# Running the last tiles of one stage and the first tiles of the next in one program block, with three row maxima moved to the turn into the attention

## The chip, the cores and the metric

The kernel runs on one core of a Trainium2 chip. The metric is the device time of one execution in microseconds, given as the median of several executions. PE is the matrix engine (TensorE), PEld its weight loads, DVE is VectorE, ACT is ScalarE, POOL is GpSimd, and SP is the engine whose queue issues nearly all transfers. Each engine works through its own instructions strictly in the order in which they are written and waits for the others on semaphores.

## The reference

An input x of 2 x 1024 rows with 512 columns goes through six steps, each preceded by a layer norm over the 512 columns and added back to x. All is float32.

```python
x = x + 0.5 * lora_ffn(layernorm(x))        # base 512x512, router over 8 experts, top 2, rank 16
x = x + sparse(layernorm(x))                # 512x512, whole 32x32 blocks masked out
x = x + 0.5 * lora_ffn(layernorm(x))
x = x + 0.5 * (layernorm(x) @ w.T)          # w = wscale * sign(weight) + wbias
x = x + attention(layernorm(x))             # q, k, v, o: 512x512; 32 heads of 16; rotary; causal
x = x + 0.5 * (layernorm(x) @ w.T)
```

The attention has 1024 queries and 1024 keys in each of the 2 batches, a causal mask, and a softmax whose row maximum is subtracted before the exponential.

## The kernel before

The rows of x are 16 tiles of 128 rows, and x stays on the chip throughout. Three functions run one after the other, each with its own semaphores, PSUM banks and block of five engine programs.

**`ffn_stages`** does the first four steps. Its loops run over T = 0 to 63, 16 tiles for each step; T = 48 to 63 are the fourth step (`BIN_FFN`). For tile T, PE turns the normalised tile T + 2 (`transpose_x`, 4 transposes) and does 12 matmuls of 512 columns (`project`: float32 is split into a high and a low part, 3 matmuls for each of 4 chunks). ACT rounds the turned tile to its high part (`round_x`) and normalises tile T + 3. DVE takes the statistics of tile T + 4, forms the low part of tile T + 1 (`rest_of_x`), and adds the product of tile T - 1 to x (`add_to_x`). POOL turns variances into inverse deviations.

**`qkv_and_attention`** has two phases. In the projection, over N = 0 to 15, PE turns tile N + 4 (`turn`), projects v for tile N (`project_v`, 12 matmuls) and a quarter of q or k for four tiles (`project_pair`, 24 matmuls). DVE multiplies the result by the rotary tables (`multiply`), POOL adds (`rotate`, `low_part`), and ACT and DVE cut the result in three bfloat16 parts (`high_and_middle`, `rest_of`). SP stores these parts (`store`) and later loads them back as rows of a group of 4 heads (`load`). Before its N loop each engine has a start-up in which tiles 0 to 3 are normalised, turned and split one after the other.

Then come 16 groups of 4 heads (`attend`). The maximum of each row of scores is taken a group ahead. A maximum unit is a matmul of up to 512 keys into one of three PSUM banks, the ring (PE, `max_unit`), and a reduction (DVE, `maximum`). A group has 48 of them, in the list `UNITS`. When all are done, DVE negates the maxima and cuts them in three parts (`negate_step`, 4 steps), PE turns these (`turn_max`), DVE copies them out (`take_turned`), and SP writes them into the query rows (`load_max`), so that a score matmul already subtracts the maximum. The 48 scores of a group go through three banks of their own to ACT, which takes the exponential; then follow the value matmuls (`value`).

The maxima of group 0 are woven into N = 12 to 15 of the projection. Group 0 itself carries all 48 maxima of group 1, the turn of group 1, and the first 24 of group 2. Each later group carries the second 24 of the next group and the first 24 of the one after that. `woven` writes the order of PE's instructions in a group by a small clock of its own: it takes the next ring unit or the next score, whichever it reckons free first.

## Time and profile before

| | |
|---|---|
| Median of 3 executions | 1073.28 us (1071.82 to 1073.52) |
| The profiled execution: its time | 1070.41 us |
| The profiled execution: its span | 1068.2 us |
| PE busy | 1020.4 us (96%) |
| DVE busy | 762.5 us (71%) |
| ACT busy | 564.8 us (53%) |
| POOL busy | 280.7 us (26%) |
| Mean granted clock of PE | 0.979 of full speed |

The span runs from the first to the last instruction; 2.2 us of the execution lie around it. In time the program reads: the first four steps up to 292.5 us, the projection up to about 458 us, the attention up to 957 us, and the last two steps after that. Rows of the timeline have the start in us, the duration, the engine, the line, the operation, what it writes and reads, and in brackets how long the engine was idle before and what released it.

### The profile page before, as it was taken

What the parts mean: (1) busy time and instruction counts of PE and PEld (TensorE: products, weight loads), DVE (VectorE), ACT (ScalarE), POOL (GpSimd) and SP (SyncE); (2) the same over time, 40 slices, a digit from 0 to 9 for tenths busy, and PEclk for the clock granted to TensorE, in tenths of its full rate; (3) what the DMA queues carried; (4) which work ended last, traced back from release to release, by engine and by line L of the source; (5) the groups of instructions that cost most, each with busy time, mean ns of one, the idle gap of its engine ahead of it and who ended that gap; (6) DMA issues with size and microseconds to landing.
All of it is one profiled execution on the core that took longest, in us unless ns stands there. A gap on an engine that the chain in (4) does not pass through costs nothing. (4 is left out here: it accounts for less than half of the span.)

```text
span 1068.2 us, 19077 instructions
## 1 busy us (share of the span) xinstructions
PE 1020.4 (96%) x6350; PEld 636.9 (60%) x6350; DVE 762.5 (71%) x2284; ACT 564.8 (53%) x1185; POOL 280.7 (26%) x509
## 2 busy tenths in 40 slices
PE   5999999999969999969999999999999999989998
PEld 4888778887758887523444444434444444338886
DVE  4777557766457667978888988888889888413564
ACT  3544454443213333244677777667776777772342
POOL 2554895443136664540000000000000000000131
PEclk8999999999979999988999999999999999999999
DMA  8501000000012345554354443334444430000012
GB/s 264 217 2 78 2 1 1 2 2 1 1 40 66 95 113 136 125 107 96 77 82 60 62 56 44 44 42 61 61 61 61 61 51 14 2 1 1 1 69 89
DMA packets 46604, 62.61 MB, mean 59 GB/s; under 512 B 12200, under 2 KB 24872, under 8 KB 46000
## 3 DMA queue, kind: packets, MB, share of 16 engines
q1 hardware_dynamic: 44736, 60.79, 27.7%
q8 instruction: 49, 0.80, 0.4%
q10 hardware_dynamic: 1776, 0.66, 0.3%
q14 instruction: 43, 0.35, 0.1%
HBM read 42.16 MB, written 18.87 MB: 57 GB/s over the span
## 5 line engine op out<-in xcount | busy, mean ns | idle before, releaser
L1461 ACT ACTIVATE att_probs<-att_bank 128x512 f32<-128x512 f32 (+3 forms) x768 | 326.4, 497 | 144.8 <-PE att_bank L1351 133.6
L1591 DVE CUSTOM_DVE_ANT_0 att_bank<-att_bank,att_behind 128x128 f32<-128x128 f32 (+3 forms) x512 | 247.1, 501 | 31.4 <-PE att_bank L1317 30.4
L1347 PE MATMUL att_bank<-att_q_rows,att_k_rows 99*128 99x512 bf16 (+3 forms) x768 | 224.7, 331 | 10.3 <-DMA att_q_rows<-att_neg_turned 5.7
L1317 PE MATMUL att_bank<-att_k_rows,att_q_rows 96*128 96x512 bf16 (+3 forms) x768 | 224.3, 334 | 4.8 <-DVE att_part_max L1591 3.1
L1595 DVE TENSOR_REDUCE att_part_max<-att_bank 128x1 f32<-128x512 f32 x256 | 175.8, 687 | 10.5 <-PE att_bank L1317 8.8
L1365 PE MATMUL att_bank<-att_probs,att_v_rows 128*32 128x512 f32 (+3 forms) x1536 | 160.4, 497 | 0.0
L1317 PEld LDWEIGHTS att_bank<-att_k_rows,att_q_rows 96*128 96x128 bf16 x768 | 65.8, 98 | 154.7 <-DVE att_part_max L1591 77.5
L1347 PEld LDWEIGHTS att_bank<-att_q_rows,att_k_rows 99*128 99x128 bf16 x768 | 73.6, 98 | 80.1 <-ACT att_probs L1461 45.2
L303 PE MATMUL ffn_y_bank<-w_hi,ffn_xt_lo 128*128 128x512 f32 x256 | 109.4, 427 | 2.2 <-DVE x L537 0.9
L1351 PE MATMUL att_bank<-att_ident_b,att_causal 128*128 128x128 bf16 x512 | 108.0, 220 | 0.0
L304 PE MATMUL ffn_y_bank<-w_lo,ffn_xt_hi 128*128 128x512 f32 x256 | 101.6, 397 | 0.0
L305 PE MATMUL ffn_y_bank<-w_hi,ffn_xt_hi 128*128 128x512 f32 x256 | 101.2, 395 | 0.0
L1512 POOL COPY att_v_rows<-v_then_o 128x512 f32<-128x512 f32 x16 | 9.8, 614 | 347.6 <-PE att_bank L1365 347.5
L537 DVE SCALAR_TENSOR_TENSOR x<-ffn_y_bank,x 128x512 f32<-128x512 f32 x64 | 43.7, 683 | 51.1 <-POOL x L475 32.8
L1591 DVE DVE_READ_ACCUMULATOR2_ANT att_part_max<- 128x1 f32 x512 | 72.3, 141 | 0.0
L1351 PEld LDWEIGHTS att_bank<-att_ident_b,att_causal 128*128 128x128 bf16 x512 | 50.3, 98 | 25.7 <-issue 0.8
L502 DVE TENSOR_TENSOR ffn_xt_lo<-ffn_xt_bank,ffn_xt_hi 128x512 fp32r<-128x512 f32 x64 | 44.2, 691 | 28.1 <-ACT ffn_xt_hi L374 26.6
L374 ACT CAST ffn_xt_hi<-ffn_xt_bank 128x512 fp32r<-128x512 f32 x64 | 37.8, 591 | 47.7 <-PE ffn_y_bank L305 47.7
L888 DVE TENSOR_TENSOR end_xt_lo<-end_xt_bank,end_xt_hi 128x512 fp32r<-128x512 f32 x32 | 22.1, 692 | 53.9 <-ACT end_xt_hi L782 53.9
L381 ACT ACTIVATE ffn_xn<-x,ffn_shift,ffn_rstd 128x512 f32<-128x512 f32 x64 | 51.9, 811 | 13.0 <-POOL ffn_shift L440 13.0
L487 DVE BATCH_NORM_STATS2 ffn_stats<-x 128x6 f32<-128x512 f32 x64 | 43.9, 687 | 19.3 <-DMA x<-in_L_attn_data 12.6
L1365 PEld LDWEIGHTS att_bank<-att_probs,att_v_rows 128*32 128x32 f32 x1536 | 30.2, 108 | 46.1 <-ACT att_probs L1461 29.9
(166 smaller groups left out, 1766.5 us busy)
## 6 DMA issues: line engine op xcount, KB each, us to landing
att_q_rows<-q_parts SPq DMA_DIRECT2D x96, 128.0 KB, 4.3
att_k_rows<-k_parts SPq DMA_DIRECT2D x96, 128.0 KB, 7.4
q_parts<-att_parts SPq DMA_DIRECT2D x48, 128.0 KB, 2.4
k_parts<-att_parts SPq DMA_DIRECT2D x48, 128.0 KB, 2.4
x<-in_L_attn_data SPq DMA_DIRECT2D x4, 1024.0 KB, 12.8
out<-x SPq DMA_DIRECT2D x16, 256.0 KB, 2.1
raw<-in_L_ffn_W_base SPq DMA_DIRECT2D x1, 1024.0 KB, 7.9
raw_mask<-in_L_attn_mask SPq DMA_DIRECT2D x1, 1024.0 KB, 8.0
```

The costliest lines, as they stand in the source:

```text
L303: nc.tensor.matmul(y_bank[p][:], xt_lo[p][:, c, :], g.w_hi[k][:, c, :], start=(c == 0), stop=False)
L304: nc.tensor.matmul(y_bank[p][:], xt_hi[p][:, c, :], g.w_lo[k][:, c, :], start=False, stop=False)
L305: last = nc.tensor.matmul(y_bank[p][:], xt_hi[p][:, c, :], g.w_hi[k][:, c, :], start=False, stop=(c == KC - 1 and not lora(T)))
L381: nc.scalar.activation(xn[p][:], g.x[:, T % TILES, :], ACT.Identity, bias=shift[p][:], scale=rstd[p][:]).then_inc(xn_ready, 1)
L502: nc.vector.tensor_tensor(xt_lo[p][:], xt_bank[p][:], xt_hi[p][:].bitcast(F32), ALU.subtract).then_inc(lo_ready, 1)
L1317: nc.tensor.matmul(bank[:, 0:w], q_rows[buf][0:ROWS, h, i * P:(i + 1) * P], k_rows[buf][0:ROWS, h, half * D:half * D + w], start=True, sto ...
L1347: last = nc.tensor.matmul(bank[:, 0:z - a], k_rows[buf][0:ROWS + 3, h, j * P:(j + 1) * P], q_rows[buf][0:ROWS + 3, h, a:z], start=True, st ...
L1351: last = nc.tensor.matmul(bank[:, 0:P], causal[:], ident_b[:], start=False, stop=True)
L1365: last = nc.tensor.matmul(o_bank[half][32 * h:32 * h + 32, a - half * D:z - half * D], v_rows[buf][:, j, h, :], probs[j % 2][:, h, a:z], s ...
L1461: nc.scalar.activation(probs[j % 2][:, h, a:z], scores[n % NBANK][:, 0:z - a], ACT.Exp, scale=float(HD) ** -0.5).then_inc(exped, 1)
L1591: nc.vector.tensor_tensor_reduce(out=bank[:, 0:w], in0=bank[:, 0:w], in1=behind[:, D - w:D], scale=1.0, scalar=NEG, op0=ALU.add, op1=ALU.m ...
L1595: nc.vector.tensor_reduce(part_max[:, h, i, half:half + 1], bank[:, 0:w], AX.X, ALU.max).then_inc(ring_done, 1)
```

## The change

The functions get one shared set of 8 PSUM banks, and `ffn_stages` no longer opens a block. It returns five functions, one for each engine, of which four yield after each tile T. `qkv_and_attention` runs them inside its own block and puts the work of its start-up between the tiles:

```diff
+        def ahead(T, first):
+            N = (T - first) // 2
+            return N if T >= first and (T - first) % 2 == 0 else None
+        SUMMED, SCALED, TURNED, ROUNDED, SPLIT = 53, 54, 55, 56, 57
...
-            for N in range(SUPER):
-                turn(N)
+            for T in before.tensor(pe):
+                N = ahead(T, TURNED)
+                if N is not None and N < SUPER:
+                    turn(N)
+            pe.wait_ge(g.qkv_lo_ready, 3 * KC)
             for N in range(TILES):
-                if N + SUPER < TILES:
-                    turn(N + SUPER)
...
                 for m, _ in enumerate(itertools.chain(project_v(N), project_pair(N))):
+                    if m == TURN_IN and N + SUPER < TILES:
+                        turn(N + SUPER)
...
-            ones_below(0)
-            for N in range(AHEAD):
-                inverse_deviation(N)
+            pool.wait_ge(rstd_ready, AHEAD)
+            ones_below(0)
```

`TURN_IN` is 3. `ones_below(0)` fills 3 rows of `k_rows` with ones on POOL. ACT rounds the attention's tiles at T = 56, 58, 60, 62; DVE takes their statistics at T = 53 to 63 (odd), normalises at T = 54 to 62 (even) and splits at T = 57 to 63 (odd). The tables cos and sin are loaded as soon as the third step is done. `statistics` now waits until its tile of x is finished.

The first place is the end of the first four steps on PE. Before (L305 is the last matmul of `project`, L1280 is `turn`, L1289 the first matmul of `project_v`):

```order
L305 MATMUL ffn_y_bank<-w_hi,ffn_xt_hi 128x512
L106 UNCONDITIONAL_BRANCH
L1274 UNCONDITIONAL_BRANCH
L1280 MATMUL att_bank<-identity,att_xn_4451 128x128 x4
L1280 MATMUL att_bank<-identity,att_xn_4452 128x128 x4
L1280 MATMUL att_bank<-identity,att_xn_4451 128x128 x4
L1280 MATMUL att_bank<-identity,att_xn_4452 128x128 x4
L1280 MATMUL att_bank<-identity,att_xn_4451 128x128 x4
L1289 MATMUL att_bank<-w_hi_v,att_xt_lo_4447 128x512
```

Now, behind the last matmul of the fourth step (L297 is that matmul's line, L1304 to L1306 are `project_v`, L1293 is `turn`):

```order
L297 MATMUL bank<-w_hi,ffn_xt_hi 128x512
L1304 MATMUL bank<-w_hi_v,att_xt_lo_51 128x512
L1305 MATMUL bank<-w_lo_v,att_xt_hi_49 128x512
L1306 MATMUL bank<-w_hi_v,att_xt_hi_49 128x512
L1304 MATMUL bank<-w_hi_v,att_xt_lo_51 128x512
L1293 MATMUL bank<-identity,att_xn_53 128x128 x4
L1305 MATMUL bank<-w_lo_v,att_xt_hi_49 128x512
```

Of the five turns that stood ahead of the first v projection, the fifth now stands inside it, and the other four stand behind the matmuls of tiles T = 55, 57, 59 and 61.

On DVE, one of these odd tiles now reads so (T = 57; L479, L494, L484 and L529 are the fourth step's own statistics, split, aggregate and addition; L1585, L1589 and L1600 are the attention's statistics, aggregate and split):

```order
L479 BN_STATS ffn_stats<-x 128x6
L494 TENSOR_TENSOR ffn_xt_lo<-bank,ffn_xt_hi 128x512
L484 BN_AGGR ffn_mean_var<-ffn_stats 128x2
L529 SCALAR_TENSOR_TENSOR x<-bank,x 128x512
L1585 BN_STATS att_stats_89<-x 128x6
L1589 BN_AGGR att_mean_var_93<-att_stats_89 128x2
L1600 TENSOR_TENSOR att_xt_lo_51<-bank,att_xt_hi_49 128x4x128
```

The last three rows are what has come to such a tile.

The second part of the change is at the turn of group 0:

```diff
+        EARLY = 3
+        FIRST_SCORE = 2500
...
-                        main_at = exp_done[what[1] - NBANK] + LATENCY if what[1] >= NBANK else 0.0
+                        main_at = exp_done[what[1] - NBANK] + LATENCY if what[1] >= NBANK else FIRST_SCORE * is_first(G)
...
-                        turn_max(0, NU, ring[NU % NBANK], 1)
+                        pe.wait_ge(rows_loaded[1], LOADS)
+                        for k in range(EARLY):
+                            max_unit(UNITS[k], 0, NU + k, ring[(NU + k) % NBANK], 1)
+                        turn_max(0, NU + EARLY, ring[(NU + EARLY) % NBANK], 1)
...
-                    if G == 0 and n == 12:
+                    if G == 0 and n == 6:
                         rest_of(LAST)
```

The planner of group 0 now holds the first score back by 2500 of its ns. On ACT, `high_and_middle` of the last tile is cut in two: its high part stands ahead of the first exponential, its middle part stays behind the twelfth.

The second place is PE at that turn. Before (L1306 and L1307 are `project_pair`, L1324 is `turn_max`, L1347 and L1351 are a score and its causal mask, L1317 are maximum units of group 1):

```order
L1306 MATMUL att_bank<-att_xt_lo_4448,w_hi_k 128x512
L1324 MATMUL att_bank<-att_ident_b,att_neg_parts 96x128
L1307 MATMUL att_bank<-att_xt_hi_4446,w_hi_k 128x512
L1347 MATMUL att_bank<-att_q_rows_4457,att_k_rows_4460 128x512
L1351 MATMUL att_bank<-att_ident_b,att_causal 128x128
L1317 MATMUL att_bank<-att_k_rows_4461,att_q_rows_4458 128x128
L1317 MATMUL att_bank<-att_k_rows_4461,att_q_rows_4458 128x256
```

Now (L1332 are maximum units of group 1, L1339 is `turn_max`, L1322 the last of `project_pair`, L1362 and L1366 the first score and its mask):

```order
L1332 MATMUL bank<-att_k_rows_65,att_q_rows_62 128x128
L1332 MATMUL bank<-att_k_rows_65,att_q_rows_62 128x256
L1332 MATMUL bank<-att_k_rows_65,att_q_rows_62 128x384
L1339 MATMUL bank<-att_ident_b,att_neg_parts 96x128
L1322 MATMUL bank<-att_xt_hi_50,w_hi_k 128x512
L1332 MATMUL bank<-att_k_rows_65,att_q_rows_62 128x512 x2
L1332 MATMUL bank<-att_k_rows_65,att_q_rows_62 128x128
L1332 MATMUL bank<-att_k_rows_65,att_q_rows_62 128x512
L1332 MATMUL bank<-att_k_rows_65,att_q_rows_62 128x256
L1332 MATMUL bank<-att_k_rows_65,att_q_rows_62 128x512
L1362 MATMUL bank<-att_q_rows_61,att_k_rows_64 128x512
L1366 MATMUL bank<-att_ident_b,att_causal 128x128
```

Three maximum units stand ahead of the turn and six more ahead of the first score. At the other end of group 0 there are 15 maximum units behind the group's last score, where there were 21.

The third place is DVE at the same point, now (L1636, L1637, L1640, L1643 and L1646 are the negation, L1625 a maximum in two rows, L1650 is `take_turned`):

```order
L1636 TENSOR_REDUCE att_row_max<-att_part_max 128x32
L1637 TENSOR_SCALAR att_neg_parts<-att_row_max 128x32
L1625 ISA bank,att_part_max<-bank,att_behind 128x128
L1625 ISA att_part_max 128x1
L1640 SCALAR_TENSOR_TENSOR att_neg_rest<-att_row_max,att_neg_parts 128x32
L1625 ISA bank,att_part_max<-bank,att_behind 128x256
L1625 ISA att_part_max 128x1
L1643 CAST att_neg_parts<-att_neg_rest 128x32
L1625 ISA bank,att_part_max<-bank,att_behind 128x384
L1625 ISA att_part_max 128x1
L1646 TENSOR_TENSOR att_neg_parts<-att_neg_rest,att_neg_parts 128x32
L1650 COPY att_neg_turned<-bank 96x128
```

Before, the five rows of the negation stood one behind the other with nothing between them, and `multiply` of the last tile followed the copy as it does now.

## Rows read from the trace of the kernel before

**Rows 1.** The page, part 1: busy time, share of the span, instructions

```profile
PE 1020.4 (96%) x6350; PEld 636.9 (60%) x6350; DVE 762.5 (71%) x2284; ACT 564.8 (53%) x1185; POOL 280.7 (26%) x509
```

**Rows 2.** Timeline from the last matmul of step four to the first projections

```profile
292.13 0.39 PE L305 MATMUL ffn_y_bank<-w_hi,ffn_xt_hi 128*128 128x512 f32 x1
...
293.72 3.51 POOL L1503 MEMSET att_k_rows<- 3x4096 bf16 x1
...
298.23 0.55 DVE L1560 TENSOR_SCALAR att_xn<-x,att_mean_var,att_rstd 128x512 f32<-128x512 f32 x1 [3.18 <-POOL att_rstd L1488]
...
298.83 1.11 PE L1280 MATMUL att_bank<-identity,att_xn 128*128 128x128 f32 x4 [6.32 <-DVE att_xn L1560]
...
307.00 0.78 PE L1289 MATMUL att_bank<-w_hi_v,att_xt_lo 128*128 128x512 f32 x1
...
311.33 0.40 PE L1305 MATMUL att_bank<-att_xt_hi,w_lo_q 128*128 128x512 f32 x1
```

**Rows 3.** Stretch: its length, PE, PEld, DVE, ACT, POOL busy, PEclk, DMA share, GB/s

```profile
300.00:304.00 4.00, 2.23 (x8) 1.43 (x8) 3.83 (x9) 1.47 (x3) 1.49 (x4) 0.50 0.00 0
```

**Rows 4.** Timeline of PE: a turn between matmuls of the projection

```profile
334.04 0.60 PE L1280 MATMUL att_bank<-identity,att_xn 128*128 128x128 f32 x4
...
334.71 0.40 PE L1290 MATMUL att_bank<-w_lo_v,att_xt_hi 128*128 128x512 f32 x1
334.94 0.40 PE L1291 MATMUL att_bank<-w_hi_v,att_xt_hi 128*128 128x512 f32 x1
```

**Rows 5.** Timeline of DVE: one tile of step four

```profile
255.37 0.69 DVE L502 TENSOR_TENSOR ffn_xt_lo<-ffn_xt_bank,ffn_xt_hi 128x512 fp32r<-128x512 f32 x1 [1.28 <-ACT ffn_xt_hi L374]
...
256.64 0.68 DVE L487 BATCH_NORM_STATS2 ffn_stats<-x 128x6 f32<-128x512 f32 x1
258.60 0.69 DVE L502 TENSOR_TENSOR ffn_xt_lo<-ffn_xt_bank,ffn_xt_hi 128x512 fp32r<-128x512 f32 x1 [1.28 <-ACT ffn_xt_hi L374]
```

**Rows 6.** Line L1560 (DVE normalises): ns shortest/median/longest, first and last start

```profile
L1560 DVE TENSOR_SCALAR att_xn<-x,att_mean_var,att_rstd x16: 538/1012/1021, 298.2 to 397.2; 128x512 f32<-128x512 f32 x16
```

**Rows 7.** Timeline of all engines at the turn of group 0

```profile
455.03 1.76 DVE L1603 TENSOR_SCALAR att_neg_parts<-att_row_max 128x32 bf16<-128x32 f32 x1
456.78 3.76 SPq L1229 DMA_DIRECT2D k_parts<-att_parts  x6
457.56 0.23 PE L1324 MATMUL att_bank<-att_ident_b,att_neg_parts 128*96 128x128 bf16 x1 [2.27 <-issue]
457.82 0.22 DVE L1616 COPY att_neg_turned<-att_bank 96x128 bf16<-96x128 bf16 x1 [0.37 <-PE att_bank L1324]
459.91 0.68 DVE L1583 TENSOR_TENSOR att_prod<-att_bank,att_cos 128x512 f32<-128x512 f32 x1
460.58 0.86 SPq L1242 DMA_DIRECT2D att_q_rows<-att_neg_turned  x1
461.89 1.26 POOL L1500 TENSOR_TENSOR att_prod<-att_prod 128x512 f32<-128x512 f32 x1
463.74 0.61 PE L1347 MATMUL att_bank<-att_q_rows,att_k_rows 99*128 99x512 bf16 x1 [5.67 <-DMA att_q_rows<-att_neg_turned]
464.49 0.60 ACT L1461 ACTIVATE att_probs<-att_bank 128x512 f32<-128x512 f32 x1 [9.94 <-PE att_bank L1351]
464.60 0.30 DVE L1591 CUSTOM_DVE_ANT_0 att_bank<-att_bank,att_behind 128x128 f32<-128x128 f32 x1 [4.00 <-PE att_bank L1317]
```

**Rows 8.** Timeline inside group 0: the last tile's parts on ACT and DVE

```profile
471.47 1.12 ACT L1433 CAST att_parts<-att_prod 128x1024 bf16<-128x1024 f32 x1
472.63 1.23 DVE L1572 TENSOR_TENSOR att_prod<-att_prod,att_parts 128x1024 f32<-128x1024 f32 x1 [1.04 <-ACT att_parts L1433]
474.84 0.48 ACT L1461 ACTIVATE att_probs<-att_bank 128x384 f32<-128x384 f32 x1
```

**Rows 9.** Stretches, columns as in rows 3: all of group 0, and its end

```profile
463.74:507.25 43.51, 39.53 (x249) 14.73 (x250) 37.27 (x125) 23.01 (x52) 7.46 (x6) 0.89 0.56 100
497.39:507.25 9.86, 7.85 (x22) 2.09 (x23) 9.59 (x33) 0.59 (x1) 0.61 (x1) 0.70 0.83 116
```

149 lines of the change are left out of this document (89 added, 60 removed).

## The prediction

> **What bounds the kernel now.** I read the page first: PE is busy for 96% of the span [rows 1], so time can only come out of the few stretches in which PE stands still or crawls. A list of PE's waits then showed where they are, and three places matter here. The timeline around each of them comes next.
>
> The first is the seam between the first four steps and the projection. PE's last matmul of step four starts at 292.13, and steady matmuls start 0.23 us apart (334.71 to 334.94) [rows 4], so its slot ends at 292.36. The first v matmul starts at 307.00 and the first `project_pair` matmul at 311.33 [rows 2]. Between 292.36 and 307.00 PE does five turns and nothing else: 14.64 us. The reader is to see a chain, one engine at a time: POOL first fills rows with ones (293.72, for 3.51 us), only then gives the first inverse deviation, for which DVE had been idle 3.18 us, and only then can PE turn, after 6.32 us of idleness [rows 2]. It also pays for the pause afterwards: the granted clock is 0.50 there, the lower of the two levels, 1.2 GHz [rows 3], and the 12 v matmuls take 311.33 - 307.00 = 4.33 us where 12 x 0.23 = 2.8 us is the steady price.
>
> The second is the turn of group 0. PE is idle 2.27 us for the negated maxima, then 5.67 us until SP's transfer of them has landed, at 463.74; DVE is idle 4.00 us until 464.60 [rows 7]. What gates the transfer is not the copy on DVE (457.82, 0.22 us long) but SP's queue: six stores stand ahead of it from 456.78 for 3.76 us, and it is issued at 460.58 [rows 7].
>
> The third is the end of group 0, where only maxima are left: 497.39 to 507.25 is 9.86 us with DVE busy for 9.59 of them [rows 9]. Over the whole group DVE is busy 37.27 of 43.51 us [rows 9]. So this group, which has 72 maxima where later ones have 48, ends when DVE is through, and DVE work that is done before 463.74 shortens it.
>
> **Part one, the seam.** The work of the start-up is not removed, it is laid beside step four. PE: four turns go between its tiles. A turn between matmuls costs 334.71 - 334.04 = 0.67 us less one matmul slot of 0.23, so 0.44 us [rows 4]; four are 1.76 us, which PE now pays in full. The v projection then follows at 292.36 + 1.76 = 294.12, if nothing waits. It holds the fifth turn: 2.80 + 0.44 us, so the first `project_pair` matmul comes at 297.36 in place of 311.33. **Gain 13.97 us**, of which 1.5 us is the clock that no longer falls. From there on the projection has the same work in the same order but for the turns, which stand three matmuls later than before.
>
> What hides the rest: DVE. A tile of step four lasts 258.60 - 255.37 = 3.23 us and has DVE idle for 1.28 us of it [rows 5]. An odd tile gets statistics (0.68 us as in step four [rows 5]), an aggregate for which I take 0.15, and from T = 57 a split like L502, of which one starts 0.6 to 0.7 us before the next thing: together 1.5 us. An even tile gets a normalisation, 0.54 to 1.02 us [rows 6]. Two tiles with one turn last 6.46 + 0.44 = 6.90 us and leave 2.56 + 0.44 = 3.0 us, into which 2.0 to 2.5 us have to go. It fits, and DVE may run some tenths late inside an odd tile: its split `rest_of_x` ends at about 256.0 for a tile whose matmuls start when the next 3.23 us are nearly over, some 2 us later. From T = 60 on the step's own statistics have ended and there is more room. Without that cover the eleven extras would cost up to 6 x 0.83 + 5 x 1.02 + 4 x 0.69 = 12.8 us, nearly all of the gain.
>
> A rule of the Trainium skill speaks to the two ends of the normalisation. The row shows the same instruction at 0.54 us (the first, with POOL quiet) and 1.01 in the median [rows 6]. "SBUF — State Buffer", section "SBUF: two separate sides", says that a DVE operation in a two-port mode and a GpSimd operation lock one another out for the whole instruction. By that rule the long value holds wherever POOL computes deviations, and an even tile's 1.02 us leaves 0.5 us of the 3.0; without it the short value leaves 1.0 us. The sum is 13.97 by both; the second rival below, which has 0.10, would have 0.05 by the short value.
>
> POOL: two small operations per tile; it has nothing else to do there. The filling with ones now lies behind its last deviation and ahead of tile 6, whose turn comes two N later, each N being 36 x 0.23 + 0.44 = 8.7 us of PE. ACT: one rounding of 0.6 us in every second tile, beside two operations of 1.3 us. SP: the tables are loaded while step four runs. The v projection of tile 0 writes the bank of T = 62 and waits for its addition, which is done by then. Taken: 0 for all of these; bound: one late link costs PE 0.3 to 1 us once.
>
> **Part two, the turn.** I keep the old clock, as if the seam had not moved. On DVE three maxima of 128, 256 and 384 columns now stand between the four steps of the negation. At the group's end a maximum costs DVE 9.86 / 21 = 0.47 us [rows 9]; three are 1.4 us at most, less at these widths; I take 1.2 (bounds 0.8 and 1.4). The copy moves from 457.82 to about 459.0, and is still ahead of SP's 460.58: the transfer lands at 463.74 as before. `multiply`, queued behind it, ends at 459.91 + 0.6 + 1.2 = 461.7.
>
> PE now has six further maxima ahead of the first score. Three fit in the ring at once; the sixth needs the third to be reduced, 461.7 + 3 x 0.47 = 463.1, and so the first score is ready to go at about 463.4, a little ahead of the transfer. DVE does the six from 461.7 to 461.7 + 2.8 = 464.5, where before it was idle.
>
> ACT has the high part of the last tile ahead of its first exponential. It waits for POOL's rotation, 461.89 + 1.26 + 1.2 = 464.35 [rows 7], and takes 1.12 [rows 8]: the first exponential starts at 465.5 where it was 464.49 [rows 7]. Loss 1.0 us on ACT; but in the middle of the group ACT lost 474.84 - 471.47 = 3.37 us to both parts and to DVE between them [rows 8], and now only the middle part, about 1.1. DVE does the rest of that tile behind its six maxima: idle from 464.5 to 465.5, then 1.14, to 466.6.
>
> At 466.6 DVE had finished three of the group's maxima before. Now nine are done, and the rest as well (1.14 us, with a wait of 1.04 ahead of it [rows 8]). Six maxima and this are 2.8 + 1.14 + 1.04 = **5.0 us ahead**. A second way to count: the tail behind the last score shrinks from 21 to 15 maxima, 6 x 0.47 = 2.8, and the scores end earlier by ACT's 3.37 - 1.1 - 1.0 = 1.3, at most 2.3 if the late start is made good: 4.1 to 5.1. I take **4.6 us**. Bounds: 0 if the waits come back elsewhere in the group, and at the top 43.51 - 37.27 = 6.2, as much as all of DVE's idleness in the group [rows 9].
>
> **Sum:** 14.0 + 4.6 = 18.6 us. The span goes from 1068.2 to 1049.6, the profiled time from 1070.41 to 1051.8. The median of the runs shown is 2.9 us above the profiled one; taken from it, 1073.28 - 18.6 = 1054.7.
>
> **Rivals.** *The turn gives nothing (chance 0.14).* If `multiply` ends later than I have it by more than 0.3 us, the six maxima hold the first score back, and the late first exponential adds 1.0; DVE's waits then return further on. For it: the margin is small, PE's order is fixed, and the ring has three banks. Against: a score held back by some tenths leaves DVE at work, and DVE ends the group. With a gain of 0 to 1.5 left: 1057.8 to 1059.3, say 1058.7.
>
> *DVE becomes the bound of the last tiles of step four (0.10).* For it: room of 0.5 us in two tiles. If each pair of tiles ran 1 us over, PE would lose about 5 us in the stretch: 1059.7. With the whole 12.8 us exposed it would be 1067.5.
>
> *The change doesn't do what it says (0.01).* Some engine's queue holds the v projection until its start-up is through all the same. Against: the order shows turns inside step four. Only the turn's gain would be left: 1068.7.
>
> *Slower than before (0.02).* A turn now stands in the middle of a v accumulation, and PE waits there with the projection behind it. The first eligible is tile 4, so twelve turns. DVE normalises a tile one N earlier. DVE would have to be late by most of an N of 8.7 us before PE waits at all, and 18.6 / 12 = 1.55 us of waiting at each turn decides; at 2 us each it is 24 us, 1073.28 - 18.6 + 24 = 1078.7. Nothing in the projection's new order is that long.
>
> **How the numbers follow.** The main case, both parts as worked out, has 0.73, and its own range is 1051.5 to 1057: 18.6 with 6.2 at the top and 3 at the bottom of part two, and 1 us of a late link, and as much again between medians. That leaves 0.27 to the rivals. The range of 1051 to 1060 takes in the first two. 0.2% is 2.1 us, about what a measurement of this kernel can tell from no change; faster 0.96, same 0.015, slower 0.025.
>
> **What would show it.** Right for part one: PE without a pause between step four and the first v projection, no stretch at clock 0.50 there, and no PE wait from T = 53 to 63. Right for part two: the transfer of the maxima issued straight behind the six stores, six maxima ahead of the first score, DVE's 4.00 us gone, and fewer than 8 us of maxima alone at the group's end. Wrong: a wait of PE on `rest_of_x` near T = 57, a first score later than the landing of the maxima, or a group 0 of still 43 us.

## The result, and the profile after

The changed kernel takes 1049.84 us in the median of four executions (1048.17 to 1050.71), the kernel before 1072.96 us on the same chip (1071.82 to 1073.52). The ratio is 0.9782, with a 95% interval of 0.9767 to 0.9798: 23.1 us faster. The forecast was 1054.7 us with a range of 1051 to 1060. The direction was right; the size was 4.9 us short, and the measured time lies below the range.

The profiled execution of the changed kernel took 1050.71 us, its span is 1048.8 us. Against the profiled execution of before that is 19.7 us, close to the 18.6 us of the sum. So there are two things to explain: 1.1 us between the sum and the pair of traces, and 3.4 us between the pair of traces and the medians.

The page of the changed kernel, part 1, answers to [rows 1]. PE does the same 6350 matmuls in 3.5 us less:

```profile
PE 1016.9 (97%) x6350; PEld 635.7 (61%) x6350; DVE 763.5 (73%) x2284; ACT 564.6 (54%) x1185; POOL 280.5 (27%) x509
```

The timeline of the changed kernel at the seam, which answers to [rows 2] (L297 ends step four, L1304 begins v, L1320 is the first of `project_pair`, L1530 fills with ones, L1594 normalises):

```profile
290.44 0.54 DVE L1594 TENSOR_SCALAR att_xn<-x,att_mean_var,att_rstd 128x512 f32<-128x512 f32 x1
...
294.16 0.39 PE L297 MATMUL bank<-w_hi,ffn_xt_hi 128*128 128x512 f32 x1
294.26 3.51 POOL L1530 MEMSET att_k_rows<- 3x4096 bf16 x1
294.39 0.39 PE L1304 MATMUL bank<-w_hi_v,att_xt_lo 128*128 128x512 f32 x1
...
295.92 2.13 DVE L1594 TENSOR_SCALAR att_xn<-x,att_mean_var,att_rstd 128x512 f32<-128x512 f32 x1
...
297.59 0.40 PE L1320 MATMUL bank<-att_xt_hi,w_lo_q 128*128 128x512 f32 x1
```

The v projection follows 0.23 us behind the last matmul of step four, and the first matmul of `project_pair` starts at 297.59 where it stood at 311.33 [rows 2]: 13.74 us earlier. The windows of the changed kernel (columns as in [rows 3]) show the clock there, and then group 0 and its end, which answer to [rows 9]:

```profile
294.00:298.00 4.00, 4.00 (x21) 3.31 (x20) 3.37 (x4) 0.80 (x2) 3.70 (x2) 1.00 0.00 0
450.11:487.69 37.58, 36.15 (x240) 14.15 (x241) 33.62 (x113) 23.49 (x52) 8.28 (x9) 0.91 0.62 110
480.16:487.69 7.53, 6.13 (x36) 1.88 (x34) 7.53 (x27) 1.17 (x4) 0.61 (x1) 0.85 0.90 124
```

The granted clock is 1.00 at the seam where it was 0.50 [rows 3]. Group 0 lasts 37.58 us where it lasted 43.51 [rows 9], 5.93 us less. The window of its end starts at the last score. Before, that score stood a little ahead of the stretch in [rows 9], in the timeline of PE:

```profile
496.29 0.23 PE L1347 MATMUL att_bank<-att_q_rows,att_k_rows 99*128 99x128 bf16 x1
```

So the tail behind the last score went from 507.25 - 496.29 = 10.96 us to 7.53. The timeline of the turn and of what follows it answers to [rows 7, 8] (L1637 is the first cut of the negation, L1339 the turn, L1650 the copy, L1332 a maximum, L1362 a score, L1454 the high part, L1606 the rest):

```profile
441.31 1.77 DVE L1637 TENSOR_SCALAR att_neg_parts<-att_row_max 128x32 bf16<-128x32 f32 x1
...
443.07 3.77 SPq L1241 DMA_DIRECT2D k_parts<-att_parts  x6
...
444.45 0.34 PE L1339 MATMUL bank<-att_ident_b,att_neg_parts 128*96 128x128 bf16 x1 [2.53 <-DVE att_neg_parts L1646]
444.83 0.22 DVE L1650 COPY att_neg_turned<-bank 96x128 bf16<-96x128 bf16 x1 [0.43 <-PE bank L1339]
446.89 0.86 SPq L1254 DMA_DIRECT2D att_q_rows<-att_neg_turned  x1
447.77 0.69 DVE L1625 CUSTOM_DVE_ANT_0 bank<-bank,att_behind 128x512 f32<-128x512 f32 x1
448.57 1.42 PE L1332 MATMUL bank<-att_k_rows,att_q_rows 96*128 96x512 bf16 x3 [2.26 <-DVE att_part_max L1625]
450.11 0.61 PE L1362 MATMUL bank<-att_q_rows,att_k_rows 99*128 99x512 bf16 x1
450.45 1.04 ACT L1454 CAST att_parts<-att_prod 128x1024 bf16<-128x1024 f32 x1 [9.61 <-POOL att_prod L1527]
451.40 1.75 ACT L1485 ACTIVATE att_probs<-bank 128x512 f32<-128x512 f32 x3
451.53 1.23 DVE L1606 TENSOR_TENSOR att_prod<-att_prod,att_parts 128x1024 f32<-128x1024 f32 x1 [0.67 <-ACT att_parts L1454]
```

The reader is to see that PE still pauses twice, 2.53 us ahead of the turn and 2.26 us for the ring, but DVE no longer does: from 445.37 on it has `multiply` and then the maxima one behind the other, where it was idle for 4.00 us [rows 7]. The first score follows the maxima at once.

### The profile page after: what moved, and what is told of

Its sections match the earlier page's. It is cut to its first block and busy times, and to the rows that moved or that the text cites. A ratio compares the mean times of both kernels' runs of the same rounds, so it can differ in the third digit from the quotient of the medians.

```text
span 1048.8 us, 19063 instructions
## 1 busy us (share of the span) xinstructions
PE 1016.9 (97%) x6350; PEld 635.7 (61%) x6350; DVE 763.5 (73%) x2284; ACT 564.6 (54%) x1185; POOL 280.5 (27%) x509
## 5 line engine op out<-in xcount | busy, mean ns | idle before, releaser
L1485 ACT ACTIVATE att_probs<-bank 128x512 f32<-128x512 f32 (+3 forms) x768 | 326.9, 497 | 129.7 <-PE bank L1366 118.9
L1625 DVE CUSTOM_DVE_ANT_0 bank<-bank,att_behind 128x128 f32<-128x128 f32 (+3 forms) x512 | 247.1, 501 | 25.6 <-PE bank L1332 24.6
L1362 PE MATMUL bank<-att_q_rows,att_k_rows 99*128 99x512 bf16 (+3 forms) x768 | 225.8, 332 | 4.6
L1332 PE MATMUL bank<-att_k_rows,att_q_rows 96*128 96x512 bf16 (+3 forms) x768 | 224.5, 334 | 4.7 <-DVE att_part_max L1625 3.3
L1629 DVE TENSOR_REDUCE att_part_max<-bank 128x1 f32<-128x512 f32 x256 | 175.9, 687 | 10.8 <-PE bank L1332 9.2
L1380 PE MATMUL bank<-att_probs,att_v_rows 128*32 128x512 f32 (+3 forms) x1536 | 160.6, 497 | 0.0
L1332 PEld LDWEIGHTS bank<-att_k_rows,att_q_rows 96*128 96x128 bf16 x768 | 65.7, 98 | 153.9 <-DVE att_part_max L1625 77.0
L1362 PEld LDWEIGHTS bank<-att_q_rows,att_k_rows 99*128 99x128 bf16 x768 | 73.7, 98 | 74.1 <-ACT att_probs L1485 44.8
L295 PE MATMUL bank<-w_hi,ffn_xt_lo 128*128 128x512 f32 x256 | 109.8, 429 | 2.1 <-DVE x L529 0.9
L1366 PE MATMUL bank<-att_ident_b,att_causal 128*128 128x128 bf16 x512 | 108.2, 221 | 0.0
L296 PE MATMUL bank<-w_lo,ffn_xt_hi 128*128 128x512 f32 x256 | 101.5, 397 | 0.0
L297 PE MATMUL bank<-w_hi,ffn_xt_hi 128*128 128x512 f32 x256 | 101.3, 396 | 0.0
L529 DVE SCALAR_TENSOR_TENSOR x<-bank,x 128x512 f32<-128x512 f32 x64 | 43.7, 683 | 49.5 <-POOL x L467 32.6
L1625 DVE DVE_READ_ACCUMULATOR2_ANT att_part_max<- 128x1 f32 x512 | 72.3, 141 | 0.0
L1366 PEld LDWEIGHTS bank<-att_ident_b,att_causal 128*128 128x128 bf16 x512 | 50.5, 99 | 26.6 <-issue 1.1
L494 DVE TENSOR_TENSOR ffn_xt_lo<-bank,ffn_xt_hi 128x512 fp32r<-128x512 f32 x64 | 44.2, 691 | 22.0 <-ACT ffn_xt_hi L366 20.5
L479 DVE BATCH_NORM_STATS2 ffn_stats<-x 128x6 f32<-128x512 f32 x64 | 43.9, 686 | 19.7 <-DMA x<-in_L_attn_data 12.3
L1380 PEld LDWEIGHTS bank<-att_probs,att_v_rows 128*32 128x32 f32 x1536 | 30.2, 108 | 46.0 <-ACT att_probs L1485 29.3
```

Of the source, the lines that this page charges most:

```text
L295: nc.tensor.matmul(y_bank[p][:], xt_lo[p][:, c, :], w_hi[k][:, c, :], start=(c == 0), stop=False)
L296: nc.tensor.matmul(y_bank[p][:], xt_hi[p][:, c, :], w_lo[k][:, c, :], start=False, stop=False)
L297: last = nc.tensor.matmul(y_bank[p][:], xt_hi[p][:, c, :], w_hi[k][:, c, :], start=False, stop=(c == KC - 1 and not lora(T)))
L494: nc.vector.tensor_tensor(xt_lo[p][:], xt_bank[p][:], xt_hi[p][:].bitcast(F32), ALU.subtract).then_inc(lo_ready, 1)
L1332: nc.tensor.matmul(bank[:, 0:w], q_rows[buf][0:ROWS, h, i * P:(i + 1) * P], k_rows[buf][0:ROWS, h, half * D:half * D + w], start=True, sto ...
L1362: last = nc.tensor.matmul(bank[:, 0:z - a], k_rows[buf][0:ROWS + 3, h, j * P:(j + 1) * P], q_rows[buf][0:ROWS + 3, h, a:z], start=True, st ...
```

## The experiments

Twelve kernels and then six more, some of them the same kernel again. All times are medians; the ratio is to the kernel before on the same chip.

| run | what it is | median us | ratio, interval |
|---|---|---|---|
| e1_before_again | before | 1072.48 | 0.9993 [0.9982, 1.0004] |
| e1_after_again | changed | 1050.27 | 0.979 [0.9775, 0.9804] |
| e1_seam_only | part one alone | 1058.51 | 0.9863 [0.9849, 0.9878] |
| e1_turn_only | part two alone | 1065.04 | 0.9938 [0.9925, 0.995] |
| e2_parts_only | part one, and only the last tile's parts of part two | 1053.97 | 0.9827 [0.9813, 0.984] |
| e2_fill | part one, pause in group 0 filled | 1057.23 | 0.9857 [0.9842, 0.9872] |
| e2_no_hold | changed, first score not held back | 1053.41 | 0.9823 [0.9809, 0.9836] |
| e2_no_early | changed, no maxima inside the negation | 1053.07 | 0.9821 [0.9807, 0.9836] |
| e3_ones_late | before, filling with ones moved | 1069.45 | 0.9968 [0.9955, 0.9982] |
| e3_fill_turn | changed, pauses filled at turn and (by mistake) tail | 1052.02 | 0.9812 [0.9791, 0.9834] |
| e3_fill_end | changed, pauses ahead of the last steps filled | 1050.20 | 0.9793 [0.9772, 0.9815] |
| e3_fill_both | both of these | 1050.72 | 0.9802 [0.978, 0.9824] |
| e4_after | changed | 1050.72 | 0.9799 [0.9783, 0.9815] |
| e4_fill_turn2 | changed, both pauses at the turn filled | 1051.41 | 0.9805 [0.9789, 0.9821] |
| e4_hold_more | changed, first score held back further | 1051.10 | 0.9804 [0.9787, 0.9821] |
| e4_max_first | changed, transfer ahead of the stores | 1048.14 | 0.9774 [0.9757, 0.9791] |
| e5_max_first_again | the same | 1050.22 | 0.9789 [0.9775, 0.9802] |
| e5_max_first_end | the same, pauses at the end filled | 1049.64 | 0.9775 [0.9762, 0.9789] |

**The two parts apart.** The seam kernel is the changed one with part two undone; the turn kernel is the one before with part two put in.

```diff
 # seam_only, against the changed kernel
-        EARLY = 3
-        FIRST_SCORE = 2500
+        EARLY = 0
+        FIRST_SCORE = 0
...
-                    if G == 0 and n == 6:
+                    if G == 0 and n == 12:
                         rest_of(LAST)
```

On ACT, `high_part` and `middle_part` of the last tile went back together behind the twelfth exponential, and with the early maxima goes PE's wait for their rows. The turn kernel has the same lines in the other direction.

> The kernel before, unchanged, once more. In the first profile its execution took 1070.41 us against 1071.8 to 1073.5 in the others. Theory A (the pause at the seam costs an amount that differs from execution to execution, since the clock comes back at different moments): its executions spread over 2 us or more, and the differences lie in the stretch from 292 to 312 us of the span or at the turn of group 0. Theory B (the spread lies elsewhere, at the start or in the attention, and has nothing to do with the change): the spread is as wide but that stretch is the same to 0.3 us. Both: median 1072 to 1073.5.

> The changed kernel, unchanged, once more, for the comparison on the same chip. Theory A: its executions spread less than those of the kernel before, and the gain of the medians is 22 to 24 us. Theory B: the spread is the same and the gain on this chip can fall anywhere from 19.4 (the difference of the two profiled spans) to 23.

> The changed kernel with the second part undone: no maxima ahead of the turn, the first score not held back in the planner, the last tile's parts behind the twelfth exponential. The two traces give the seam 13.7 us. Theory A: the medians give more, 15.5 to 17.5 us, as the seam's pause was dearer in most executions than in the one profiled; 1055.5 to 1057.5. Theory B: 13.4 to 14.2 us, 1058.8 to 1059.5. Its profile should show the first score's wait of 5.7 us again.

> The kernel before with the second part alone. The two traces give 5.8 to 5.9 us (group 0 lasted 43.51 and then 37.58 us, less 0.1 at the turn itself); my forecast had 4.6. Theory A: 5.5 to 6.2, 1067. If the second part were the one that the traces undersized it would be 8 to 9 us, 1064.

Part one alone brings 14.0 us (1072.54 on that chip less 1058.51); the forecast had 13.97. Part two alone brings 7.5 us, and on top of part one 8.2 us; the forecast had 4.6. By the ratios of the table the three are 14.7, 6.6 and 7.8 us, so such differences are good to some 0.9 us. The miss is in part two. The theory among the expectations that looked for the missing microseconds at the seam, in a pause whose price varies, fell: the seam brought what it should, and in a second profile of the kernel before the stretch from the last matmul of step four to the first `project_pair` is the same to 0.3 us (311.33 - 292.13 = 19.20 and 310.47 - 291.50 = 18.97). A pause whose price varies there is, but in the middle of group 0.

The traces say where. The kernel before, profiled a second time, has a group 0 of 45.83 us. Its windows, group 0 and a stretch in the middle of it:

```profile
463.11:508.94 45.83, 42.06 (x250) 15.94 (x251) 37.57 (x125) 23.55 (x52) 7.40 (x6) 0.84 0.54 94
474.00:478.00 4.00, 3.60 (x18) 1.06 (x19) 2.65 (x13) 2.79 (x5) 2.72 (x3) 0.79 0.01 3
```

The same stretch in the first profile of before, the one the forecast was made from:

```profile
474.00:478.00 4.00, 3.75 (x24) 1.48 (x24) 3.35 (x13) 3.06 (x7) 2.87 (x4) 1.00 0.01 2
```

The group was 2.3 us shorter there, and in the middle of it the clock stayed up. In both executions PE had stood still just before, for a maximum (L1317) that DVE could not reduce while it did the last tile's parts. Timeline of PE, first profile of before:

```profile
474.18 0.39 PE L1317 MATMUL att_bank<-att_k_rows,att_q_rows 96*128 96x512 bf16 x1 [1.71 <-DVE att_part_max L1591]
...
475.70 1.07 PE L1365 MATMUL att_bank<-att_probs,att_v_rows 128*32 128x512 f32 x8
```

and the second profile of the same kernel:

```profile
474.33 0.39 PE L1317 MATMUL att_bank<-att_k_rows,att_q_rows 96*128 96x512 bf16 x1 [1.44 <-DVE att_part_max L1591]
...
475.85 1.55 PE L1365 MATMUL att_bank<-att_probs,att_v_rows 128*32 128x512 f32 x8
```

Once the eight value matmuls took 1.07 us, once 1.55. The longer pause kept the clock and the shorter one lost it: the length of the pause does not decide alone, and one profile shows one outcome.

The 2.3 us are not all from there. Up to these value matmuls the first execution had used 475.70 - 463.74 = 11.96 us of the group and the second 475.85 - 463.11 = 12.74, so 0.8 us were lost ahead of the pause, where the clock was the lower in the second too (from the first score to 474 us it was 0.83 in the one and 0.71 in the other). The other 1.5 us came behind it. A third profile with the same group 0, that of e3_ones_late below, separates the two: its clock was 0.69 over 462 to 473, then it paused for 1.48 us and kept the clock. Its timeline of PE:

```profile
473.50 0.39 PE L1317 MATMUL att_bank<-att_k_rows,att_q_rows 96*128 96x512 bf16 x1 [1.48 <-DVE att_part_max L1592]
```

and its windows, group 0 and the stretch from the pause on:

```profile
462.14:506.51 44.37, 40.32 (x249) 15.53 (x250) 37.38 (x125) 23.45 (x52) 7.35 (x6) 0.88 0.55 96
473.00:481.00 8.00, 7.43 (x51) 2.70 (x51) 6.87 (x25) 6.07 (x13) 6.22 (x4) 1.00 0.30 83
```

By these executions the fall in the middle costs 45.83 - 44.37 = 1.5 us. The other 44.37 - 43.51 = 0.9 go with the lower clock behind the first score; no run tests these by themselves.

**Is it the clock or the pause?** In the seam kernel the same pause is 1.64 us long. Either it is removed by moving the last tile's parts, or it is left as it is and filled with useless matmuls (`behind` holds zeros there, and they are added to a bank of outputs):

```diff
 # parts_only, against the changed kernel
-        EARLY = 3
-        FIRST_SCORE = 2500
+        EARLY = 0
+        FIRST_SCORE = 0
 # fill, against seam_only: ahead of ring unit 15 of group 0
+                        if G == 0 and n == 15:
+                            for _ in range(3):
+                                nc.tensor.matmul(o_bank[1][0:32, 0:256], behind[:, 0:32], behind[:, 0:256],
+                                                 start=False, stop=False, skip_group_check=True)
```

> The changed kernel without its early maxima and without the held-back first score: of part two only the last tile's high part (ahead of the first exponential) and its rest (on DVE at unit 6 in place of 12) stay moved. Theory of the second clock fall: what costs the seam-only kernel its extra time is the pause of the matrix engine of 1.64 us in the middle of group 0, behind the last tile's parts, after which the granted clock fell to 0.68; with the parts moved that pause is gone, so most of part two's 8.2 us over the seam-only kernel (1058.5) should be here already: 1053 to 1055, with the clock at 1.00 from the middle of group 0 on. Rival, only maxima done early count: the parts alone give 1 to 1.5 us, 1057 to 1057.5.

> The seam-only kernel with three useless float32 matmuls of 256 columns (adding zeros to a bank of outputs) in the middle of group 0, exactly where the matrix engine stood still for 1.64 us. Theory of the second clock fall: the pause is filled, the clock stays at 1.00 behind it, and although work is added the kernel gets 1 to 2 us faster: 1056.5 to 1057.5. Rival, the pause itself (waiting on DVE) is what costs and the clock only follows it: 1058.5 to 1060 (unchanged, or longer by the added matmuls).

Timeline of PE in the seam kernel (L1332 a maximum, L1380 the value matmuls):

```profile
461.78 0.39 PE L1332 MATMUL bank<-att_k_rows,att_q_rows 96*128 96x512 bf16 x1 [1.64 <-DVE att_part_max L1624]
...
463.55 1.93 PE L1380 MATMUL bank<-att_probs,att_v_rows 128*32 128x512 f32 x8
```

and its windows, group 0 and the stretch from that pause on:

```profile
451.19:496.17 44.98, 41.29 (x249) 15.41 (x250) 37.22 (x125) 23.11 (x52) 7.34 (x6) 0.84 0.56 96
461.00:465.00 4.00, 3.22 (x15) 0.89 (x15) 3.08 (x12) 2.79 (x5) 2.32 (x2) 0.68 0.04 6
```

The timeline of PE with the pause filled (L1399 are the useless matmuls):

```profile
458.79 1.48 PE L1399 MATMUL bank<-att_behind 128*32 128x256 f32 x6
460.56 0.39 PE L1332 MATMUL bank<-att_k_rows,att_q_rows 96*128 96x512 bf16 x1 [0.29 <-DVE att_part_max L1628]
...
462.08 1.06 PE L1380 MATMUL bank<-att_probs,att_v_rows 128*32 128x512 f32 x8
```

and the same two windows:

```profile
450.05:493.63 43.58, 40.96 (x255) 15.49 (x256) 37.21 (x125) 23.07 (x52) 7.63 (x8) 0.89 0.58 98
461.00:465.00 4.00, 3.93 (x29) 1.53 (x28) 3.35 (x11) 3.06 (x8) 3.49 (x4) 1.00 0.05 12
```

DVE does the same 37.2 us of work in both, PE has six matmul rows more in the second, and the group is 1.4 us shorter: 44.98 against 43.58. The value matmuls take 1.06 us where they took 1.93, and the clock is 1.00 where it was 0.68. In the medians it is 1.3 us, by the ratios 0.6; their intervals overlap, so the timing alone would not settle it. The 1.4 us are one execution against one, and a pause can also leave the clock up by itself, as above. They agree with the 1.5 us that the fall cost in the kernel before, and of four profiled executions with the pause two show the fall, while none of the sixteen in which it is filled or removed does. The parts kernel came out as the clock theory had it (1053.97 of 1053 to 1055, and not 1057 to 1057.5): its window of group 0:

```profile
450.01:492.04 42.03, 39.29 (x249) 14.90 (x250) 37.01 (x125) 23.14 (x52) 7.59 (x8) 0.91 0.60 102
```

It is 3.0 us shorter than the seam kernel's, with nearly the same DVE work. The clock and the pause itself are both in it. About half of part two is this: the last tile's parts in another place, and no maximum moved.

**The early maxima and the held-back score.**

```diff
 # no_hold
-        FIRST_SCORE = 2500
+        FIRST_SCORE = 0
 # no_early
-        EARLY = 3
+        EARLY = 0
 # hold_more
-        FIRST_SCORE = 2500
+        FIRST_SCORE = 4500
```

> The changed kernel with the three early maxima, but the planner no longer holds back the first score: fewer maxima stand between the turn and the first score, and more at the group's end. If maxima done during the wait count at 0.47 us of DVE each, this loses 1 to 1.5 us to the changed kernel (1050.3): 1051.3 to 1051.8. If the six maxima hold the first score back (the first score followed the third wait for the ring closely, at 450.11), it loses nothing or gains up to 1 us: 1049.5 to 1050.3.

> The changed kernel without the three maxima between the steps of the negation; the planner still holds the first score back by 2500 ns, so these three come behind the turn in place of ahead of it. If DVE's work ahead of the first score is what counts, it loses three maxima of 128 to 384 columns, 1.0 to 1.4 us: 1051.3 to 1051.7. If they only lengthen the negation (they delay the copy by about 1.2 us) and the transfer is gated by SP's stores anyway, DVE idles less later and the loss is under 0.5 us: 1050.3 to 1050.8.

> The changed kernel with the first score held back by 4500 in place of 2500 of the planner's ns, so that more maxima stand ahead of the first score and fewer behind the last. If the number behind the last score alone decides (0.47 us each, three to four fewer), it gains 1 to 1.5 us: 1048.6 to 1049.2. If the first score now waits for maxima in place of the transfer, scores start about 2 us later and the gain is eaten up: 1050 to 1052.

The first two missed. Taking away either half costs 2.8 to 3.1 us, about twice what was expected, although both halves together brought 3.7 us (1053.97 to 1050.27): neither does much alone. The traces say the same: group 0 lasts 40.90 us without the hold and 41.53 without the early ones, 42.03 with neither and 37.53 to 37.58 with both. Without the hold, a score that waits for the transfer stands ahead of the maxima on PE, and DVE is idle behind `multiply`, as the timeline of DVE in that kernel shows:

```profile
451.69 0.70 DVE L1625 CUSTOM_DVE_ANT_0 bank<-bank,att_behind 128x512 f32<-128x512 f32 x1 [3.40 <-PE bank L1332]
```

Without the early ones, 7 maxima are through PE ahead of the first score in place of 9, and the planner's order leaves 18 behind the last score, counted in the trace, where the changed kernel has 15, the kernel without the hold 19 and the parts kernel 21. The third came out as its second theory had it. Holding back further makes the first score late:

```profile
452.68 0.61 PE L1362 MATMUL bank<-att_q_rows,att_k_rows 99*128 99x512 bf16 x1
```

That is 158.7 us behind the first v matmul (293.99), where the changed kernel beside it has 156.0 (449.75 less 293.77). The tail is shorter, 5.76 us from the last score to group 1 in place of 7.6, and group 1, counted from the first v matmul, starts 1.2 us later all the same. The medians, 1051.10 and 1050.72 on the same chip, can't be told apart. So the number of maxima behind the last score counts only while the first score isn't late.

**The seam taken apart.** In the kernel before, the filling with ones moved behind the first four inverse deviations:

```diff
-            ones_below(0)
             for N in range(AHEAD):
                 inverse_deviation(N)
+            pool.wait_ge(rstd_ready, AHEAD)
+            ones_below(0)
```

> The kernel before with a single move on POOL: the filling with ones (3.51 us) stands behind the four inverse deviations of the start-up, no longer ahead of them. It splits the seam's 14 us into the filling and the rest of the chain. If the chain through POOL is what held the matrix engine (6.32 us of idleness ahead of the first turn, of which the deviation came after the filling), the first turn comes up to 3.2 us earlier (DVE had been idle 3.18 us for the deviation): 1069.5 to 1070.5. If something else ends at the same time (the low part of tile 0, or a filling that now locks DVE out of the first normalisations for 3.5 us), the gain is under 1.5 us: 1071.0 to 1072.8.

It brought 3.0 us (1072.44 to 1069.45), as the chain had it. The timeline of that kernel, POOL and PE:

```profile
295.56 0.55 POOL L1488 TENSOR_TENSOR att_rstd<-att_var_eps,att_neg_half 128x1 f32<-128x1 f32 x1
...
296.81 0.66 PE L1280 MATMUL att_bank<-identity,att_xn 128*128 128x128 f32 x4 [3.63 <-DVE att_xn L1561]
...
304.77 0.78 PE L1289 MATMUL att_bank<-w_hi_v,att_xt_lo 128*128 128x512 f32 x1
305.00 3.51 POOL L1503 MEMSET att_k_rows<- 3x4096 bf16 x1
```

PE's wait ahead of the first turn falls from 6.32 us [rows 2] to 3.63. So 3 of the 14 us were an order of two lines on POOL, and 11 needed the merged block.

**Filling the pauses that are left.** The same kind of useless matmul in the changed kernel, at the turn of group 0 (256 columns, into the bank of outputs that is not yet in use) and between the attention and the last two steps (128 columns):

```diff
+            def fill(times):
+                pe.wait_ge(v_copied, TILES)
+                for _ in range(times):
+                    nc.tensor.matmul(o_bank[0][0:32, 0:256], behind[:, 0:32], behind[:, 0:256],
+                                     start=True, stop=True, skip_group_check=True)
...
+                        fill(5)
                         turn_max(0, NU + EARLY, ring[(NU + EARLY) % NBANK], 1)
```

> The changed kernel with nine useless float32 matmuls of 256 columns (zeros) on the matrix engine where it stands still at the turn of group 0: five ahead of the turn (2.54 us idle), four where it waits for the ring (2.26 us idle). Theory that the clock falls behind pauses and costs time there: the clock no longer reads 0.57 in 444 to 451 and 0.91 in 451 to 475, and the kernel gets 0.5 to 2 us faster: 1048.3 to 1049.8. Rival, DVE bounds the group from there on, so that a faster clock at its start buys nothing: 1050.0 to 1050.6; slower still, 1051 to 1052, if the useless matmuls outlast the waits.

> The changed kernel with useless matmuls where the matrix engine waits 1.72 and 0.97 us between the attention and the last two steps: eight float32 matmuls of 128 columns ahead of the first, four ahead of the second. In the profiled execution of the changed kernel the clock fell there and the next tile's matmuls took 5.95 us in place of the 3.27 us that the executions without this fall show. Clock theory: the fall is gone in all executions and the median drops by 1.5 to 2.7 us: 1047.5 to 1048.8. Rival, the added matmuls only take the place of waiting, and the clock falls all the same: 1050.0 to 1051.0.

> Both sets of useless matmuls. If the two places are independent, the gains of the two runs before add up: 1046 to 1048, which is faster than both kernels. If only the last place pays: 1047.5 to 1048.8. If neither: 1050 to 1051.

> The changed kernel as it is, on the chip of the three runs beside it: 1049.8 to 1050.4, and 22 to 22.8 us faster than before.

> The changed kernel with five useless matmuls ahead of the turn and four more ahead of the fourth maximum of group 1 that follows it, where the matrix engine waits 2.26 us for the ring (in e3_fill_turn these four stood behind the group's last score and cost 1.7 us). Theory that the clock's fall at the turn has a price: the clock reads over 0.9 in 444 to 456, and the kernel is 0.4 to 1.2 us faster than the changed one. Rival, DVE paces the group from the turn on: within 0.3 us of the changed one.

In e3_fill_turn the second set of four stood at the wrong unit, behind the group's last score. That made it another test than the one meant. The timeline there, PE's row and DVE's:

```profile
479.68 1.89 PE L1338 MATMUL bank<-att_behind 128*32 128x256 f32 x8
481.88 0.57 DVE L1634 CUSTOM_DVE_ANT_0 bank<-bank,att_behind 128x384 f32<-128x384 f32 x1 [1.71 <-PE bank L1332]
```

PE holds DVE up for 1.71 us in the tail, and the median is 1.75 us longer than that of e1_after_again (1052.02, 1050.27), and 1.8 us longer than that of e3_fill_end, which ran on the same chip. The tail of maxima has no slack at all. In e4_fill_turn2 they stand where PE waits for the ring, and the run still does not settle the price of the clock there: SP's six stores took 4.86 us in this execution in place of 3.77, the transfer landed late, and PE paused anew for it.

```profile
443.17 4.86 SPq L1241 DMA_DIRECT2D k_parts<-att_parts  x6
...
451.34 0.61 PE L1368 MATMUL bank<-att_q_rows,att_k_rows 99*128 99x512 bf16 x1 [1.80 <-DMA att_q_rows<-att_neg_turned]
```

Its median is 0.7 us above that of the changed kernel beside it, and the intervals overlap. Filling pauses at the turn brought nothing that can be measured. e3_fill_both has the misplaced four as well; its 1050.72 us came out as the case in which neither place pays.

At the entry to the last two steps the trace looks at first as was expected. Timeline of PE, in e1_after_again:

```profile
940.84 1.08 PE L708 MATMUL end_xt_bank<-identity,end_xn 128*128 128x128 f32 x4 [0.97 <-DVE end_xt_lo L886]
...
946.79 0.60 PE L708 MATMUL end_xt_bank<-identity,end_xn 128*128 128x128 f32 x4
```

and in e3_fill_end:

```profile
940.57 0.63 PE L708 MATMUL end_xt_bank<-identity,end_xn 128*128 128x128 f32 x4 [0.16 <-DVE end_xt_lo L893]
...
943.83 0.60 PE L708 MATMUL end_xt_bank<-identity,end_xn 128*128 128x128 f32 x4
```

A tile takes 3.26 us there in place of 5.95, and the filled kernel's profiled execution took 1048.19 us. But its other four took 1050.09 to 1050.53, and its median is that of the changed kernel. The expectation of 1047.5 to 1048.8 missed. Those four left no trace, so where they lost the 2 us stays open.

Nor does this trace show that the filling kept the clock up. e2_no_early has the pauses unfilled and does the same tile in 3.26 us too, as its next turn starts at 947.60:

```profile
944.34 0.63 PE L708 MATMUL end_xt_bank<-identity,end_xn 128*128 128x128 f32 x4 [0.97 <-DVE end_xt_lo L886]
```

And e4_after, with nothing filled, had a profiled execution of 1047.97 us; the tile takes 4.16 us there. For the filling speaks only the count: the three filled kernels show no fall at this place, of the seventeen others two show none.

**The transfer ahead of the stores.** SP issues the negated maxima before tile 14's six stores:

```diff
-            for N in range(OPEN, LAST):
+            for N in range(OPEN, LAST - 1):
                 store(N)
             sp.wait_ge(ring_done, NU + EARLY + 1)
             load_max(0)
+            store(LAST - 1)
```

> The changed kernel with SP's transfer of the negated maxima issued ahead of the six stores of tile 14 in place of behind them. The transfer is then issued at once behind the copy, 1.8 us earlier, and lands about 1.8 us earlier. If it still gates the group: 0.5 to 1.5 us faster, 1048.8 to 1049.8. If the sixth maximum gates the first score (it came 0.24 us ahead of the landing) and DVE paces what follows: within 0.4 us of the changed one; the stores and the loads behind them come 1 us later, which nothing waits for.

> The changed kernel with SP's transfer of the negated maxima ahead of the six stores, as in e4_max_first. If its gain of 2.6 us there was real: 1047.7 to 1048.7, 23.5 us or more faster than before. If it was the luck of where clock falls happened, as the trace suggests (its marks stand within 0.4 us of the changed kernel's): 1049.5 to 1050.7, in the same two clusters near 1048.1 and 1050.4.

> As max_first, and with the twelve useless matmuls ahead of the last two steps of e3_fill_end. If the price of the clock's fall at the entry to the last two steps makes the two clusters, all executions are in the lower one: 1047.0 to 1048.3. If not, it spreads as max_first does: 1048 to 1050.5.

The first run looked like a gain of 2.6 us, the second did not repeat it (1050.22), and the trace of the first gives no ground for it. Timeline of SP and PE there:

```profile
445.44 0.86 SPq L1254 DMA_DIRECT2D att_q_rows<-att_neg_turned  x1
...
448.93 1.42 PE L1333 MATMUL bank<-att_k_rows,att_q_rows 96*128 96x512 bf16 x3 [2.26 <-DVE att_part_max L1626]
```

The transfer goes out behind the copy, but PE is still held by the ring, and the first score comes 155.6 us behind the first v matmul (450.14 less 294.53), where the changed kernel has 155.7 to 156.0. (In the two later traces it is 155.2, and group 1 starts at most 0.5 us earlier.) In the changed kernel the sixth maximum gates the first score, not the transfer any more. With the end filled as well it took 1049.64 us; its interval, 0.9762 to 0.9789, overlaps that of the changed kernel, 0.9767 to 0.9798. No version here is shown to beat the changed kernel.

## Why the prediction was right, and where it was wrong

**Part one was right in mechanism and size.** 13.97 us forecast, 13.74 in the pair of traces, 14.0 measured alone. The v projection starts at 294.39 (forecast 294.12), the first `project_pair` at 297.59 (297.36). PE waits nowhere between T = 53 and the v projection, and the clock reads 1.00. DVE had more room than the argument gave it: the five normalisations between the tiles took 0.54 us each, the lower end of the 0.54 to 1.02 forecast [rows 6]. The long value that the sum allowed for did not come.

**The turn went as forecast up to the first score.** The transfer is issued straight behind the six stores, as forecast, and the copy moves, but by less than the 1.2 us taken: from the start of the first cut to the copy it was 457.82 - 455.03 = 2.79 us [rows 7], and is 444.83 - 441.31 = 3.52 us, 0.7 more. `multiply` then ends 1.0 us later by the same count. ACT does the high part ahead of its first exponential, and DVE the rest behind its six maxima with a wait of 0.67 us in place of 1.04 [rows 8]. The first score follows the sixth maximum without a wait for the transfer; the forecast had the margin at 0.3 us. DVE's idle 4.00 us are gone. The first rival, that the gain of the turn is lost in new waits, did not happen.

**The step that failed is the sum for part two**, "I take 4.6 us", and in it the price of the last tile's parts in the middle of the group. The forecast counted what they cost ACT and DVE (1.14 us of work, 1.04 us of waiting). It did not count that PE stands still behind them, 1.44 to 1.71 us in the traces, and that the clock can fall behind such a pause. The parts alone were worth 4.5 us (1058.51 to 1053.97) and not 2.2; the maxima were worth 3.7 us (1053.97 to 1050.27) and not 2.8. Together 8.2 in place of 4.6. (By the ratios, which take out the chip, the two shares are 3.9 and 4.0 us.) Between the first profiles of the two kernels it is 5.93 us, since the clock had not fallen in the middle of group 0 in that of before. By the forecast's second way of counting, these 5.93 us are 3.4 of the tail (10.96 to 7.53), taken at 2.8, and 2.5 from the first score to the last (32.55 to 30.05), taken at 1.3 to 2.3: in that pair both terms were sized too small, the tail by more.

**The second failure is the carrying over.** The forecast took its sum from one execution, in which a fall of the clock that costs about 1.5 us (45.83 less 44.37) happened to be missing and the clock behind the first score was higher than in the two other profiles with this group 0 (0.9 us), and then subtracted it from the median of others: 1073.28 - 18.6. It noted that the two differed by 2.9 us and did not ask why. This difference was itself the sign that executions differ by something that the change might remove. The changed kernel has neither that pause nor that fall: the clock is 1.00 from 457 us to the turn into group 1. So the gain on the medians is larger than on the traces, by 3.4 us. About 1.5 are put down to this fall and 0.9 to the lower clock ahead of it, and 0.2 stay open. Another 0.9 come from the other side, by luck: the changed kernel's profiled execution took 1050.71 us, above its own median of 1049.84. How far its executions differ e4_after shows, 2.7 us faster than that one, 1.7 of them at the entry to the last two steps, where the first tile took 4.16 us in place of 5.98. That timed executions of before had this fall is inferred from their times and from the second profile; they left no traces themselves.

The own range of the main case, 1051.5 to 1057, took 6.2 us as the top of part two, "as much as all of DVE's idleness in the group". That bound holds only at a given clock and a given PE. Group 0 got 8.3 us shorter between the second profiles (45.83 to 37.53), 2.1 us more than the bound.

## What to carry to other kernels

A wait that is short on one engine is to be priced on the engine that stands behind it and at the clock that follows it: here a piece that cost ACT and DVE 2.2 us in the middle of a stage was worth about 4. Where the profiled execution lies 2 to 3 us off the median of its kernel, find what differs before a sum is carried from one to the other; a second profile of the unchanged kernel would have shown it. And a gain of 2 us in one median, for which the trace has no row, has to be run again before it is believed.

## What the runs showed of the hardware

The same DVE instruction took very different times by what POOL did beside it. The first cut of the negation took 1.77 us at the turn of group 0 (441.31), ending with a POOL operation of 2.13 us that had started just before it, and in the changed kernel's next turn, with POOL quiet:

```profile
474.95 0.18 DVE L1637 TENSOR_SCALAR att_neg_parts<-att_row_max 128x32 bf16<-128x32 f32 x1
```

The normalisation at 295.92 took 2.13 us in place of 0.54 and ended 0.3 us behind POOL's filling with ones (294.26 to 297.77), so a filling moved off the path still held DVE up, for 1.6 us that PE's work happened to cover. By the Trainium skill, "SBUF — State Buffer", section "SBUF: two separate sides", when one of the two engines has the shared ports, the other waits until its instruction is over; these rows agree, with 0.18 against 1.77 us for 32 columns.

The granted clock after a pause differed between two executions of one program: 1.00 in the first profile of before and 0.79 in the second, over the same 4 us, with pauses of 1.71 and 1.44 us ahead of them. Of the two other profiled executions with this pause, one kept 1.00 behind 1.48 us and one, the seam kernel's, fell to 0.68 behind 1.64.
